# Copying the first two projections out of PSUM ahead of the wait for the later weights

### What does this kernel compute?

```python
# layer 0, per image, xf is 256 x 1024
Bm = einsum('oc,bcn->bon', Wb, xf)
Cm = einsum('oc,bcn->bon', Wc, xf)
Dm = einsum('oc,bcn->bon', Wd, xf)
S = softmax(einsum('bcn,bcm->bnm', Bm, Cm), axis=-1)
x = gamma * einsum('bcm,bnm->bcn', Dm, S) + x
# layer 1
hn = group_norm(x, gamma, beta)
q, k, v = conv1x1(hn, wq, bq), conv1x1(hn, wk, bk), conv1x1(hn, wv, bv)   # 4 heads of 64
attn = softmax(einsum('bhdq,bhdk->bhqk', q, k) * 64 ** -0.5, axis=-1)
out = x + conv1x1(einsum('bhqk,bhdk->bhdq', attn, v), wp, bp)
```

### Which lines change?

ScalarE and VectorE go through one list of pairs, of a group to copy out of PSUM and a weight to split. Before, the pairs were (a0, d), (a1, q), (a2, k), (a3, v), (-, p), and ScalarE waited for `w_later` ahead of all of them. Now they are a0, a1, d, (a2, q), (a3, k), v, p, and ScalarE waits for `w_later` ahead of d, behind a0 and a1. TensorE's program and the DMA queue's are the same.

```diff
+LEAD_IN = [("a0", None), ("a1", None), (None, "d"), ("a2", "q"), ("a3", "k"), (None, "v"), (None, "p")]
 ...
             x_part_high(0, 0)
             x_part_high(0, 1)
-            act.wait_ge(later_loaded, 16)
-            for name, w in zip(FIRST_A, LATER_WEIGHTS):
-                a_high(plan_first_a, name)
-                weight_high(w)
-            weight_high(LATER_WEIGHTS[-1])
+            for name, w in LEAD_IN:
+                if name is not None:
+                    a_high(plan_first_a, name)
+                if w == LATER_WEIGHTS[0]:
+                    act.wait_ge(later_loaded, 16)
+                if w is not None:
+                    weight_high(w)
 ...
             x_part_low(0, 0)
             x_part_low(0, 1)
-            for n, (name, w) in enumerate(zip(FIRST_A, LATER_WEIGHTS)):
-                a_low(plan_first_a, name, KT + n + 1)
-                weight_low(w)
-            weight_low(LATER_WEIGHTS[-1])
+            for name, w in LEAD_IN:
+                if name is not None:
+                    a_low(plan_first_a, name, KT + FIRST_A.index(name) + 1)
+                if w is not None:
+                    weight_low(w)
```

### What did one profiled run look like?

One profiled execution on the slowest core, in us unless ns is written; L12 is line 12 of the kernel. 1 busy time (PEld: TensorE's weight loads), 2 busy tenths in 40 slices (PEclk: granted clock), 3 DMA queues, 4 the chain that ended last, 5 costly groups with the idle time before them and its releaser, 6 DMA issues.

```text
span 717.0 us, 11953 instructions
## 1 busy us (share of the span) xinstructions
PE 702.8 (98%) x3924; PEld 597.0 (83%) x3924; DVE 537.0 (75%) x878; ACT 454.7 (63%) x820; POOL 229.2 (32%) x214
## 2 busy tenths in 40 slices
PE   7999999999999999999999999999999999999996
PEld 6888888888888887878888888888887888888886
DVE  3565465456547728999888899888889888889994
ACT  4552254145226507789777789777778878778882
POOL 0120021012013303365333456333356423334440
PEclk9999999999999999999999999999999999999999
DMA  8000210040030175500257210256401165301010
GB/s 277 2 2 30 89 57 15 29 132 0 34 126 16 51 171 137 143 0 1 75 139 181 78 55 6 68 139 148 117 17 41 44 143 126 100 15 45 16 45 30
DMA packets 29101, 52.74 MB, mean 74 GB/s; under 512 B 3456, under 2 KB 5760, under 8 KB 29056
## 3 DMA queue, kind: packets, MB, share of 16 engines
q1 hardware_dynamic: 29056, 52.19, 26.3%
HBM read 18.62 MB, written 8.39 MB: 38 GB/s over the span
## 4 chain that ended last, share of the span: by engine, by line
PE 88%; DVE 4%; ACT 3%; issue 2%; DMA 1%; SPq 0%; ACTq 0%; DVEq 0%
PE acc L1096 45%; PE scores L1096 26%; PE trans L1130 18%; DVE negmax L778 2%; DMA w_later<-in_wlater 1%; DVE pt_lo L796 1%; ACT prob L585 1%; ACT pt_hi L595 1%; DVE o_sum L999 0%; ACT o_sum L699 0%; ACT h_hi L643 0%; DVE gn_sqdev L832 0%; DVE rsum L783 0%; SPq L385 0%; SPq L380 0%
## 5 line engine op out<-in xcount | busy, mean ns | idle before, releaser
L505 POOL TENSOR_SCALAR prob<-prob,rsum 128x1024 f32<-128x1024 f32 x159 | 179.2, 1127 | 469.1 <-DVE rsum L783 469.1
L595 ACT ACTIVATE pt_hi<-trans 128x512 fp32r<-128x512 f32 x320 | 174.8, 595 | 129.2 <-PE trans L1130 126.7
L778 DVE TENSOR_REDUCE negmax<-scores 128x1 f32<-128x1024 f32 x160 | 194.2, 1214 | 45.6 <-PE scores L1096 44.0
L796 DVE TENSOR_TENSOR pt_lo<-trans,pt_hi 128x512 fp32r<-128x512 f32 x320 | 204.5, 680 | 9.3 <-ACT pt_hi L595 9.0
L585 ACT ACTIVATE prob<-scores,negmax 128x1024 f32<-128x1024 f32 x160 | 179.1, 1120 | 30.1 <-DVE negmax L778 28.5
L1130 PEld LDWEIGHTS trans<-ident,prob 128*128 128x128 f32 x1280 | 147.0, 140 | 32.2 <-DVE pt_lo L796 5.1
L1130 PE MATMUL trans<-ident,prob 128*128 128x128 f32 x1280 | 168.7, 274 | 3.8 <-DVE pt_lo L796 3.2
L1096 PE MATMUL scores<-k_st,q_st 128*128 128x512 f32 x512 | 137.8, 391 | 0.0
L1096 PEld LDWEIGHTS scores<-k_st,q_st 128*128 128x128 f32 x512 | 95.9, 188 | 20.8 <-ACT prob L585 0.2
L1096 PE MATMUL acc<-pt_hi,v_st 128*128 128x512 f32 (+1 forms) x264 | 108.0, 410 | 1.8 <-DVE pt_lo L796 1.8
L1096 PE MATMUL acc<-pt_lo,v_st 128*128 128x512 f32 (+1 forms) x264 | 102.4, 389 | 0.0
(11 more groups left out here) (121 smaller groups left out, 893.9 us busy)
## 6 DMA issues: line engine op xcount, KB each, us to landing
k_st<-qk SPq DMA_DIRECT2D x64, 256.0 KB, 4.8
q_st<-qk SPq DMA_DIRECT2D x64, 128.0 KB, 2.4
x_raw<-in_x SPq DMA_DIRECT2D x8, 512.0 KB, 6.9
y_out<-in_x SPq DMA_DIRECT2D x16, 256.0 KB, 3.9
y_scratch<-y_out SPq DMA_DIRECT2D x16, 256.0 KB, 2.0
y_in<-y_scratch SPq DMA_DIRECT2D x4, 1024.0 KB, 7.5
y_res<-y_scratch SPq DMA_DIRECT2D x16, 256.0 KB, 3.8
out<-y_res SPq DMA_DIRECT2D x16, 256.0 KB, 2.0
```

Source lines behind the costliest of these rows:

```text
L505: nc.gpsimd.tensor_scalar(p, p, rsum[:, t % 2:t % 2 + 1], 1.0, ALU.mult, ALU.mult)\
L595: nc.scalar.activation(pt_block(pt_hi, (t // 4) % 2, t, h), trans[:, h, :].rearrange("p (j n) -> p j n", n=P), ACT.Copy).then_inc(pt_high, 1)
L778: nc.vector.tensor_reduce(negmax[:, t % 2:t % 2 + 1], scores[:, t % 2, :], AX_X, ALU.max, negate=True).then_inc(max_ready, 1)
L796: nc.vector.tensor_tensor(pt_block(pt_lo, slot, t, h), trans[:, h, :].rearrange("p (j n) -> p j n", n=P), pt_block(pt_hi, slot, t, h).bitc ...
```

### How long did it take before?

| what | before |
|---|---|
| median of 3 runs | 717.78 us |
| the profiled execution | 718.75 us, span 717.0 us |
| TensorE matmul busy | 702.8 us, 98% of the span |
| VectorE busy | 537.0 us, 75% |
| ScalarE busy | 454.7 us, 63% |
| GpSimd busy | 229.2 us, 32% |
| mean granted TensorE clock | 0.995 of full speed |

### What did the forecast say?

The prediction took TensorE to bound the kernel almost throughout, with one hole in the chain of waits ahead of 60 us. It summed 1.9 (hole) + 1.7 (clock) - 0.1 = 3.5 us to 714.3 us, range 713.2 to 715.9 us.

### Faster or slower?

The kernel needs nearly the same time, 0.28% less.

The changed kernel took 715.18 us (median of 11 runs, 713.79 to 715.83), the kernel before 717.04 us in the same comparison (11 runs, 715.36 to 719.12). The ratio is 0.9972, 95% interval 0.9959 to 0.9985: about 2.0 us faster.

What follows compares the result with a forecast made beforehand.

Steps and rivals of the forecast that it cites:

- a0 is copied when it is done, a2 starts near 13.05 us: Lead-in: ScalarE copies a0 from 11.62 to 12.22 us, VectorE ends at about 12.9, a2 starts near 13.05 us.
- The two steps for a1 end near 14.33 us, so a3 hardly waits: Lead-in: a1's two steps, 0.60 and 0.69 us from 13.02, end near 14.33 us, as a2 ends.
- The hole is worth 1.9 us: TensorE's idle stretch before a2, 13.02 to 14.99 us: the change takes 1.9 us out of it.
- Without the hole the clock stays full, worth 1.7 us: The twelve matmuls of a2 and a3 run at full clock instead of 0.60 and 0.55, worth about 1.7 us.
- the case without the clock gain: Only the clock gain at a2 and a3 fails; the time is then 716.0 us.
- The clock hangs on the hole: Lead-in: after the idle stretch a2 and a3 took 4.58 us at clock 0.60 and 0.55; without it, full clock.
- TensorE carries the gain to the end: After the lead-in: no DMA that did not move gates image 0 later, so TensorE should keep the gain.
- The 0.1 us that the sum takes off: A deduction of 0.1 us in the sum 1.9 + 1.7 - 0.1 = 3.5 us.
- The softmax doesn't start late: Later weights' splits end some 3 us earlier, nearer the first row maximum; roughly 0.9 us of slack at the third score tile.
- A later landing of the load of the later weights could take it all back: If w_later came about 4 us later, idle stretch and clock drop move behind a2, first softmax delayed: about 718.8 us.
- The time is 714.3 us: Whole kernel: 714.3 us, range 713.2 to 715.9; chance 0.90 of being faster by over 0.2%.

### Why was the prediction right in direction and too large in size?

The main cause of the measured gain is that ScalarE no longer waits for the load of the later weights before it copies a0 and a1. TensorE had stood idle for 1.97 us between a1 and a2 in the first trace and 1.58 us in another; in the changed kernel 0.13 us are left. With that wait put back and all else of the change kept, the ratio to the kernel before was 0.9997 (0.9978 to 1.0016), and a2, the third group of products, started at 14.67 us, not 13.10. The change itself measured 0.9972 (0.9959 to 0.9985), about 2.0 us, where 3.5 us were forecast.

- **a0 is copied when it is done, a2 starts near 13.05 us.** Right: 13.10 us.
- **The two steps for a1 end near 14.33 us, so a3 hardly waits.** Right: 14.33 us, and a3 starts at 14.56 us. Moving a0 alone left a3 waiting until 15.44 us and gave 0.9986 (0.9973 to 0.9999).
- **The hole is worth 1.9 us.** True between the two traces (a2 starts at 13.10 in place of 14.99 us), a little too large for the kernel. Executions of like mean clock differ by 715.84 - 714.42 = 1.42 us (0.999 and over) and 717.37 - 715.69 = 1.68 us (0.996 to 0.998). The length of the hole follows the landing of the load, 13.50 us in the trace that I read and 13.08 us in another.
- **Without the hole the clock stays full, worth 1.7 us.** This is the step that failed, by its size. The mechanism is right, and between the two traced executions the sum was right too: a2 and a3 took 4.58 us before and 3.02 after, which is 1.56 us, and the spans differ by 3.5 us. But the traced execution of before stood at a mean clock of 0.995, and of 70 other executions of that kernel only 17 (24%) are at 0.995 or less. Another trace of the same kernel shows a hole of 1.58 us and full clock behind it. The means over all executions differ by 717.26 - 714.92 = 2.34 us; less the 1.4 to 1.7 us of the hole, 0.7 to 0.9 us are left for the clock, an estimate by subtraction. I priced at the full 1.7 us what comes only in part of the executions. The measured 715.18 us lies between the full sum (714.3 us) and the 716.0 us that I gave for the case without the clock gain.
- **The clock hangs on the hole.** Borne out by counts: executions at 0.995 or less were 19 of 82 where the hole stood empty and 0 of 59 where it was closed, shortened or filled with unused products, 24 of them with the hole filled and ScalarE's wait kept. Its price in the kernel's time wasn't confirmed separately: with 7 unused products in the hole and the wait kept the ratio was 0.9994 (0.9979 to 1.0009).
- **TensorE carries the gain to the end.** Right: 3.46 us at the first scores, 3.57 us at the last block of the same two traces. The 0.1 us that the sum takes off has no reason given, and the two traces add up without it: 1.89 us for the earlier start of a2 and 1.56 us for a2 and a3 are 3.45 us.
- **The softmax doesn't start late.** Right: the first row maximum came at 19.26 us in place of 22.36, and the exponential's sum was done at 21.80 us, 1.0 us before the first matmul of the third score tile (22.84 us); 0.9 us of slack were forecast.
- **A later landing of the load of the later weights could take it all back.** Not seen in any trace. What did come late, in one trace of the changed kernel, was Wc (6.02 us in place of 4.45), which the prediction did not name: a2 started at 14.68 us there, no earlier than in a trace of the kernel before (14.57 us).
- **The time is 714.3 us.** It came within 0.9 us, in part by luck: the 3.5 us were taken off 717.78 us, the median of three executions, while the kernel before took 717.04 us in the comparison. The sum itself was off by 1.5 us.

By the Trainium skill, *TensorE: Matmul & The Clock Gate*, section "What's actually happening", the monitor that sets the clock runs freely and isn't restarted with a kernel, so that the slow stretch at the start of one kernel comes out differently from run to run. The executions here agree in that one program shows a mean clock of 0.994 to 1.000. A monitor of that kind would explain why a hole of one place is answered by a drop in some executions only, and so would a hole that varies in length with the landing of the load. For the hole at the start the traces don't tell the two apart: 1.97 us had a drop behind it, 1.58 us and, with the wait put back, 1.44 us had none. Near the end of the kernel they do: a wait of 1.85 us stands there in all eight traces, with a drop behind it in six and none in two. No run here shows the monitor itself. What share of the executions of before had the drop at the start isn't known exactly, since the mean clock doesn't say where a drop was. An estimate: in the eight traces 0.999 and over means no drop, 0.997 or 0.998 one, and 0.995 two. Counted so, the kernel before has 62 drops in 70 executions and the kernels with the hole closed, shortened or filled 28 in 59; the difference, 0.89 - 0.47, is 0.4 drops in an execution. At 1.56 us each that is about 0.6 us for the clock, near the 0.7 to 0.9 us from the subtraction.

### What carries over to other kernels?

An engine that runs in program order should wait for a load only in front of the first instruction that reads it; work that is ready, and that frees a buffer for TensorE, goes ahead of that wait. Where TensorE bounds the kernel, a hole in its work has a sure price, its length, and an uncertain one, the clock behind it: before the second is put into a sum, look at the clocks of many executions, and at where the traced one lies among them. Here it took 718.75 us, 1 us above the median of three executions, and gave 3.5 us where 2.0 were to be had.

### What did the runs show of the hardware that I had not expected?

- A hole of 1.97 us lowered the clock in one trace (0.60 and 0.55 over the two windows behind it), and one of 1.58 us at the same place did not in another trace of the same program (1.00). A wait of 1.85 us near the end, the same in all eight traces, lowered it in six; the 32 products behind it took 5.6 us with the drop and 4.11 us in a trace without it. Total time of one kernel thus comes in levels, 715.84, 717.37 and 719.17 us on average for the kernel before.
- A 128x128 product of plain f32 operands stands in the trace as two matmuls, about 0.11 us apart: in the chain 7 of them, 14 matmuls, take 1.56 us, and 16, 32 matmuls, take 3.57 us. A 128x512 product of fp32r operands is one matmul, 0.23 us from the next, with four times the columns. The Trainium skill, *FP8 and Floating Point Precision*, section "TensorE Precision Notes", gives four passes for true FP32; two matmuls that take together 0.22 us for 128 columns, against 0.23 us for 512, agree with it in time.
- The landing of the first loads varies between executions: Wc at 4.45 us and at 6.02 us in two traces of the changed kernel. With the wait moved, the start hung on that load (the chain starts with it in both) and no longer on the later weights.
